# Opening stage of a pre-norm graph attention kernel rebuilt: x per head, weights in 512-column pieces, Wout scaled per head, two adjacency buffers

## The chip, the cores and the metric

The kernel runs on one core of a Trainium2 chip. The metric is the device time of one execution in microseconds (us), lower is better. The core has five engines that run their own instruction streams and wait for each other on semaphores: TensorE (PE), VectorE (DVE), ScalarE (ACT), GpSimd (POOL) and SyncE (SP, here only an issuer of DMAs), and 16 DMA engines.

## The reference

```
h  = relu(layernorm(x))                    # x: 2048 x 256, f32, eps 1e-5
q  = (h @ Wq).reshape(8, 2048, 256)        # Wq, Wk, Wv: 256 x 2048
k, v likewise
a  = q @ k^T / 16 + adj + adj              # per head; adj: 2048 x 2048, mostly zeros
a  = where(adj == 0, -1e6, a); a = softmax(a); a = where(adj == 0, 0, a)
out = (a @ v).transpose(1, 0, 2).reshape(2048, 2048) @ Wout     # Wout: 2048 x 256
y  = x + out
```

The reshape doesn't split columns into heads: head h consists of rows 256 h to 256 h + 255 of the projection, each cut into 8 pieces of 256 columns, so a head needs only 256 rows of h, but all columns of the weights, and only 256 rows of Wout.

## The kernel before

Each f32 operand of a product is split into a high and a low f16 part, and a product is three matmuls (high x high, high x low, low x high). ScalarE writes the high part (a scaled copy), VectorE the low one (scaled value minus high part). Weights are scaled by a power of two found from their largest magnitude: VectorE takes the maximum per partition (`w_max`, L584), GpSimd reduces over partitions (L253), VectorE makes the scale (`scale_of`, L602 to L605).

Opening. SP loads all of x, Wq, Wk, Wout, Wv and x again. VectorE takes statistics of all 16 row tiles of x (L575, L578), ScalarE the square root (L428), VectorE refines and normalizes 16 tiles (L595), TensorE turns them (L311), ScalarE and VectorE split them (L440, L619), and the weights are split each in one instruction of 4096 elements a partition (L432, L609). Wout is split whole and written to DRAM (L260); each head reads its 256 rows back (L287).

A head then has four parts: projections of q and k (`project_qk`), of v and the fold of Wout into v (`project_v`: kinds V and F, 16 banks), and 16 tiles of 128 query rows. All of these use four PSUM banks in turn; a bank is a unit: TensorE fills it, ScalarE copies the high part (L456), VectorE the remainder (L631, L633), and that frees the bank. For a tile, TensorE makes the scores (`scores`, L377 to L379, 24 matmuls of 512 columns), VectorE adds the bias and takes maxima in two passes (`softmax_shift`, L717, each frees two banks), then the row maximum and the shift (L722, L725), ScalarE the exponential (L460, L463) and the high part p_hi (L471), VectorE or in the first head GpSimd the low part p_lo (L733, L272), SP transposes both by DMA (L209, L214) into pT, VectorE makes denominator and reciprocal (`split_p`, L735, L738), TensorE multiplies by vw (`apply`, L387, L389, 16 matmuls each of 512 and of 256 columns) and VectorE adds to y (`update_y`, L747, L750). TensorE's order is scores of tile t + 2, then apply of tile t. There is one buffer each for p_hi and p_lo, so ScalarE may write p_hi of a tile only when both transposes of the tile before have landed.

In the first head each tile's adjacency rows are also loaded (`load_raw`, L221, into `raw`, one buffer), masked (`mask_tile`, L667), scaled (L449), combined (`bias_tile`, L675) and stored to DRAM (L267), from where later heads load them.

All order is written by hand: each engine runs its instructions as written, and a wait holds all that is behind it.

Of the kernel before, what the change touches and what calls it, by code (L numbers as in the profile page):

```python
# [6 lines left out]
def preln_graph_attention(nc, x, adj, wq, wk, wv, wout, out):  # L23
# [7 lines left out]
    P = 128  # L31
# [17 lines left out]

# [3 lines left out]
    out_t = out.rearrange("(u r c) d -> c u r d", u=2, c=H)  # L53

    bias_dram = nc.dram_tensor("bias_dram", [T // 2, 2, P, N], f32, kind="Internal").ap()
    wo_dram = nc.dram_tensor("wo_dram", [P, 2, T, D], f16, kind="Internal").ap()

    ctx = ExitStack()
    with ctx:
# [3 lines left out]
        def sem(name):  # L63
# [3 lines left out]
        w_hi = [sb(f"w{n}_hi", [P, KC, H * D], f16) for n in "qkv"]  # L67
        w_lo = [sb(f"w{n}_lo", [P, KC, H * D], f16) for n in "qkv"]
        wo = sb("wo", [P, 2, KC, D], f16)
        xT_hi = sb("xT_hi", [P, KC, N], f16)  # L70
        xT_lo = sb("xT_lo", [P, KC, N], f16)
        qT = sb("qT", [P, 2, KC, N], f16)
        kT_f = sb("kT", [P, KC * N], f32)
        kT = kT_f.bitcast(f16)[:, :].rearrange("p (s k n) -> p s k n", s=2, k=KC)
        x_nat = kT_f[:, :].rearrange("p (t d) -> p t d", d=D)
# [6 lines left out]
        p_raw = sb("p_raw", [P, 2 * N], f32)  # L82
        p_hi = p_raw.bitcast(f16)[:, 0:N]
        p_lo = p_raw.bitcast(f16)[:, N:2 * N]
        raw = p_raw[:, N:2 * N]
        pT = sb("pT", [P, 2, 2, T, P], f16)
        mask = sb("mask", [P, N], mybir.dt.uint8)
        ident = sb("ident", [P, P], f32)
        stats = sb("stats", [P, T, 6], f32)
        mv = sb("mv", [P, T, 2], f32)  # L90
        var_e = sb("var_e", [P, T], f32)
        std = sb("std", [P, T], f32)
        rstd = sb("rstd", [P, T], f32)
        newton = sb("newton", [P, T], f32)
        wmax = sb("wmax", [P, 4], f32)
        wall = sb("wall", [P, 4], f32)
        wscale = sb("wscale", [P, 4], f32)
# [5 lines left out]
        s_out = sb("s_out", [P, 1], f32)  # L103
        s_out_inv = sb("s_out_inv", [P, 1], f32)
# [9 lines left out]
        denom = sb("denom", [P, 2], f32)  # L114
        rdenom = sb("rdenom", [P, T], f32)


        stage = [vw_f[:, :], a[:, :, :].rearrange("p u n -> p (u n)"),
                 bias[:, :, :].rearrange("p u n -> p (u n)"), p_raw[:, :]]
        wo_split = pT[:, :, :, :, :].rearrange("p u s t n -> p u (s t n)")  # L120
        split_hi = [w[:, :, :].rearrange("p k n -> p (k n)") for w in w_hi] + [wo_split[:, 0, :]]
        split_lo = [w[:, :, :].rearrange("p k n -> p (k n)") for w in w_lo] + [wo_split[:, 1, :]]


        work = ctx.enter_context(nc.psum_tensor("work", [P, 4, BANK], f32))
        turn = ctx.enter_context(nc.psum_tensor("turn", [P, 2, BANK], f32))
        yps = ctx.enter_context(nc.psum_tensor("yps", [P, 2, BANK], f32))


        x_loaded = [sem(f"x_loaded{q}") for q in range(4)]  # L130
        w_loaded = [sem(f"w_loaded{n}") for n in "qkvo"]
        xres_loaded = sem("xres_loaded")
        ident_set = sem("ident_set")
        wmax_ready = sem("wmax_ready")
        wall_ready = sem("wall_ready")
        wscale_ready = sem("wscale_ready")
        w_hi_ready = sem("w_hi_ready")
        w_split = [sem(f"w_split{n}") for n in "qkvo"]
        small = sem("small")
        var_ready = sem("var_ready")  # L140
        std_ready = sem("std_ready")
# [4 lines left out]
        wo_stored = sem("wo_stored")  # L146
        wo_loaded = sem("wo_loaded")
# [9 lines left out]
        denom_summed = sem("denom_summed")  # L157
        rdenom_ready = sem("rdenom_ready")
        turn_steps = sem("turn_steps")
        y_filled = sem("y_filled")  # L160
        y_free = sem("y_free")
        y_chain = sem("y_chain")
        y_final = sem("y_final")
        raw_loaded = sem("raw_loaded")
# [8 lines left out]


        QK = 2 * KC * CP
# [6 lines left out]

        block = ctx.enter_context(nc.Block())


        @block.sync
        def _(sp):
            for q in range(4):
                sp.dma_start(x_nat[:, 4 * q:4 * q + 4, :], x[4 * P * q:4 * P * q + 4 * P, :]
                             .rearrange("(t p) d -> p t d", p=P)).then_inc(x_loaded[q], 16)  # L190
            for n, w in ((0, wq), (1, wk), (3, wout), (2, wv)):
                if n == 3:
                    sp.dma_start(stage[3].rearrange("p (t d) -> p t d", d=D),
                                 w.rearrange("(t p) d -> p t d", p=P)).then_inc(w_loaded[3], 16)
# [230 lines left out]
        def _(act):  # L425
# [407 lines left out]
```

## Time and profile before

| | |
|---|---|
| median of 3 runs | 1840.6 us (1837.66 to 1842.02) |
| span of the profiled execution (first to last instruction) | 1838.0 us |
| what lies around the span, by the median | 2.6 us |
| TensorE, VectorE, ScalarE, GpSimd busy | 1709.7, 1103.1, 775.9, 102.2 us |
| DMA moved | 304.4 MB |

A busy engine isn't one at its peak: matmuls overlap, and the duration shown of one is longer than its step. A stage is read by who waits for whom in it. "PEclk" is the clock that TensorE was granted, as a share of 2.4 GHz, where 1.2 GHz is the only other level.

### The profile page before, as it was taken

Reading aid. Unit: us, or ns where it says so; the run is one execution under the profiler, and the core shown is the slowest. Engines: PE = TensorE matmul, PEld = TensorE weight load, DVE = VectorE, ACT = ScalarE, POOL = GpSimd, SP = SyncE. Lnnn points to the kernel's source line nnn. Section 1 sums busy time; section 2 is a strip of 40 time slices with the busy share of each in tenths; the row PEclk is TensorE's granted clock in tenths of the full one; section 3 lists DMA queues with packets and bytes.
Section 4 is the critical chain, followed back from the end, with each engine's and each line's share of the span. In section 5 each row is a group of like instructions: output and inputs, shape, how many; then the busy total and the mean of one; then the engine's idle time right before and its main releaser. Section 6 shows DMA issues by size and latency. Waiting matters only on the chain.

```text
span 1838.0 us, 29993 instructions
## 1 busy us (share of the span) xinstructions
PE 1709.7 (93%) x10272; PEld 1007.2 (55%) x10272; DVE 1103.1 (60%) x1839; ACT 775.9 (42%) x799; POOL 102.2 (6%) x69
## 2 busy tenths in 40 slices
PE   1768888899999999999999999999999999999996
PEld 1554444665557555764557555675557655575553
DVE  7856676356565566556565566655565566555664
ACT  2446666243444434433434434434433434433442
POOL 0213333100000000000000000000000000000000
PEclk9889999999999999999999999999999999999999
DMA  7138888348882688538883588727784488836884
GB/s 274 60 103 232 240 240 237 89 128 198 205 195 57 165 193 197 136 84 196 205 196 78 143 195 194 181 51 185 203 198 99 120 196 196 203 67 149 220 213 104
DMA packets 561860, 304.40 MB, mean 166 GB/s; under 512 B 535344, under 2 KB 541488, under 8 KB 542512
## 3 DMA queue, kind: packets, MB, share of 16 engines
q1 hardware_dynamic: 541856, 163.61, 43.7%
q10 hardware_dynamic: 16128, 117.45, 18.3%
q0 software_dynamic: 3856, 23.07, 3.4%
q8 instruction: 13, 0.21, 0.0%
q14 instruction: 7, 0.06, 0.0%
HBM read 148.90 MB, written 20.97 MB: 92 GB/s over the span
## 4 chain that ended last, share of the span: by engine, by line
PE 67%; issue 16%; DVE 7%; ACT 5%; DMA 2%; POOL 1%; ACTq 0%; DVEq 0%; SPq 0%; POOLq 0%
PE yps L387 18%; PE work L377 9%; PE yps L389 9%; PE work L379 9%; PE work L378 9%; PE work L322 4%; PE work L324 4%; PE work L323 3%; ACT p_raw L471 3%; PE work L335 1%; DMA pT<-p_raw 1%; PE work L337 1%; PE work L336 1%; DVE a L717 1%; DVE p_raw L733 1%
## 5 line engine op out<-in xcount | busy, mean ns | idle before, releaser
L387 PE MATMUL yps<-vw,pT 128*128 128x512 f16 x2048 | 684.8, 384 | 39.7 <-DMA pT<-p_raw 39.6
L389 PE MATMUL yps<-vw,pT 128*128 128x256 f16 x2048 | 564.2, 275 | 0.0
L460 ACT ACTIVATE a<-a,shift,kappa 128x2048 f32<-128x2048 f32 x128 | 268.0, 2094 | 672.8 <-DVE shift L725 672.8
L733 DVE TENSOR_TENSOR p_raw<-a,p_raw 128x2048 f16<-128x2048 f32 x112 | 256.7, 2292 | 369.3 <-ACT p_raw L471 369.3
L377 PE MATMUL work<-kT,qT 128*128 128x512 f16 x1024 | 390.4, 381 | 17.6 <-DVE kT L631 7.6
L378 PE MATMUL work<-kT,qT 128*128 128x512 f16 x1024 | 389.6, 380 | 0.0
L379 PE MATMUL work<-kT,qT 128*128 128x512 f16 x1024 | 389.4, 380 | 0.0
L387 PEld LDWEIGHTS yps<-vw,pT 128*128 128x128 f16 x2048 | 202.4, 99 | 291.7 <-issue 40.6
L717 DVE CUSTOM_DVE_ANT_0 a<-work,bias 128x1024 f32<-128x1024 f32 x256 | 304.4, 1222 | 70.0 <-PE work L379 40.0
L471 ACT ACTIVATE p_raw<-a 128x2048 f16<-128x2048 f32 x128 | 244.5, 1910 | 64.5 <-DMA pT<-p_raw 50.0
L389 PEld LDWEIGHTS yps<-vw,pT 128*128 128x128 f16 x2048 | 202.3, 99 | 35.7
L377 PEld LDWEIGHTS work<-kT,qT 128*128 (+1 forms) x1024 | 100.2, 98 | 155.9 <-issue 38.3
L379 PEld LDWEIGHTS work<-kT,qT 128*128 (+1 forms) x1024 | 100.5, 98 | 121.7 <-issue 1.6
L378 PEld LDWEIGHTS work<-kT,qT 128*128 (+1 forms) x1024 | 100.5, 98 | 107.6 <-issue 1.1
L747 DVE SCALAR_TENSOR_TENSOR y<-yps,rdenom,y 128x256 f32 (+1 forms) x128 | 61.9, 483 | 81.8 <-PE yps L389 76.0
L456 ACT ACTIVATE vT<-work 128x512 f16<-128x512 f32 x64 | 37.1, 594 | 106.8 <-PE work L324 106.8
L335 PE MATMUL work<-wo,vT 128*128 128x256 f16 x256 | 70.7, 276 | 11.7 <-DVE vw L633 11.7
L322 PE MATMUL work<-xT_hi,wv_hi 128*128 (+1 forms) x256 | 70.7, 276 | 6.4 <-DVE half_max L717 6.1
L322 PE MATMUL work<-xT_hi,wq_hi 128*128 (+1 forms) x256 | 71.8, 281 | 5.0 <-DVE qT L631 3.2
L272 POOL TENSOR_TENSOR p_raw<-a,p_raw 128x2048 f16<-128x2048 f32 x16 | 65.5, 4092 | 147.0 <-ACT p_raw L471 147.0
L323 PE MATMUL work<-xT_lo,wq_hi 128*128 (+1 forms) x256 | 71.8, 280 | 0.0
L324 PE MATMUL work<-xT_hi,wq_lo 128*128 (+1 forms) x256 | 71.7, 280 | 0.0
(96 smaller groups left out, 1624.6 us busy)
## 6 DMA issues: line engine op xcount, KB each, us to landing
bias<-bias_dram ACTq DMA_DIRECT2D x112, 1024.0 KB, 4.9
p_raw<-in_adj_dram SPq DMA_DIRECT2D x16, 1024.0 KB, 5.0
bias_dram<-bias POOLq DMA_DIRECT2D x16, 1024.0 KB, 4.7
pT<-p_raw SPq DMA_TRANSPOSE x256, 4.5
kT<-in_x_dram SPq DMA_DIRECT2D x4, 512.0 KB, 6.1
vw<-in_L_gnn_Wq_dram SPq DMA_DIRECT2D x1, 2048.0 KB, 13.2
a<-in_L_gnn_Wk_dram SPq DMA_DIRECT2D x1, 2048.0 KB, 17.7
p_raw<-in_L_gnn_Wout_dram SPq DMA_DIRECT2D x1, 2048.0 KB, 23.0
```

The source lines that it names most:

```text
L322: pe.matmul(o, hi, xT_hi[:, k, ds(x0, R)], start=(k == 0), stop=False)
L323: pe.matmul(o, hi, xT_lo[:, k, ds(x0, R)], start=False, stop=False)
L324: last = pe.matmul(o, lo, xT_hi[:, k, ds(x0, R)], start=False, stop=(k == KC - 1))
L377: pe.matmul(work[:, b, :], hi, kT[:, 0, k, cols], start=(k == 0), stop=False)
L378: pe.matmul(work[:, b, :], hi, kT[:, 1, k, cols], start=False, stop=False)
L379: last = pe.matmul(work[:, b, :], lo, kT[:, 0, k, cols], start=False, stop=(k == KC - 1))
L387: pe.matmul(yps[:, u, :], pT[:, u, 0, m, :], vw[:, m, :, :].rearrange("p s d -> p (s d)"), start=(m == 0), stop=False)
L389: last = pe.matmul(yps[:, u, D:2 * D], pT[:, u, 1, m, :], vw[:, m, 0, :], start=False, stop=(m == T - 1))
L460: act.activation(a[:, u, :], a[:, u, :], ACT.Exp, bias=shift[:, u:u + 1], scale=kappa[:, 0:1], accum_out=row_sum[:, u:u + 1])
L471: act.activation(p_hi, a[:, u, :], ACT.Copy).then_inc(p_hi_ready, 1)
L717: dve.tensor_tensor_reduce(a[:, u, cols], work[:, 2 * half:2 * half + 2, :].rearrange("p b n -> p (b n)"), bias[:, u, cols], 1.0, MASKED, ...
L733: dve.tensor_tensor(p_lo, a[:, u, :], p_hi, ALU.subtract).then_inc(p_split, 1)
```

## The change

- x is prepared per head, 256 rows, one head ahead: head 0 in the opening, head h + 1 inside head h. VectorE takes statistics and Wout's maximum after the fourth tile of the loop, normalizes and makes Wout's scale after the sixth, takes the low parts after the tenth; TensorE turns (4 transposes) after the eighth; ScalarE writes the high parts there. GpSimd loads the next rows and makes the row scales, by a power of -0.5 and two Newton steps: ten small instructions, each waiting for the one before.
- Wq, Wk and Wv arrive in four pieces of 512 columns and are scaled, split and projected piece by piece. For Wk and Wv the maximum is taken by ScalarE as a largest sum of squares. Wv uses pT as its stage.
- Wout is loaded and scaled per head; its scale goes into the reciprocal of the denominator by a new instruction, and the multiplications of y at the start and the end go.
- The adjacency rows have two buffers of their own, and their loads another place on SP.
- ScalarE has no square root any more.

The core of the diff:

```diff
-            for t in range(T):
-                if t % 4 == 0:
-                    dve.wait_ge(x_loaded[t // 4], 16)
-                last = dve.bn_stats(stats[:, t, :], x_nat[:, t, :])
...
+            def row_scales(g):
+                pool.wait_ge(x_mv, g + 1)
+                pool.sem_inc(pool_steps, 1)
+                base = LN_STEPS * g
+                pool.tensor_scalar(var_e[:, :], mv[:, :, 1], EPS, None, ALU.add).then_inc(ln_steps, 1)
+                pool.wait_ge(ln_steps, base + 1)
+                pool.tensor_tensor(rstd[:, :], var_e[:, :], minus_half[:, :], ALU.pow).then_inc(ln_steps, 1)
...
+            def squares(n, s):
+                act.wait_ge(w_loaded[n][s], 16)
+                act.activation(w_hi[n][:, piece(s)], stage[n][:, piece(s)], ACT.Square,
+                               accum_out=wmax[:, n, s:s + 1]).then_inc(wmax_ready[n], 1)
...
-                dve.reciprocal(rdenom[:, ds(t, 1)], denom[:, u:u + 1]).then_inc(rdenom_ready, 1)
+                dve.reciprocal(rden[:, u:u + 1], denom[:, u:u + 1]).then_inc(rden_ready, 1)
+                dve.wait_ge(rden_ready, g + 1)
+                dve.tensor_tensor(rdenom[:, ds(t, 1)], rden[:, u:u + 1], s_out_inv[:, ds(h, 1)], ALU.mult
+                                  ).then_inc(rdenom_ready, 1)
...
-                if last:
-                    dve.wait_ge(y_free, g + 3)
-                    dve.tensor_scalar(yt, yt, s_out_inv[:, 0:1], None, ALU.mult).then_inc(y_final, 1)
...
+                    loop(h, 0, 2, first)
+                    row_stats(h + 1)
+                    wo_max(h + 1)
+                    loop(h, 2, 3, first)
+                    normalize(h + 1)
+                    wo_scale(h + 1)
+                    loop(h, 3, 5, first)
+                    x_low(h + 1)
+                    wo_low(h + 1)
+                    loop(h, 5, T // 2 - 1, first)
```

VectorE at the end of a tile in heads 1 to 7, before (p_raw holds p_hi and p_lo; "ISA" and REGISTER_ALU rows without operands only compute or wait):

```order
L733 TENSOR_TENSOR p_raw<-a,p_raw 128x2048 [waits p_hi_ready]
L735 ISA [waits denom_ready]
L735 SCALAR_TENSOR_TENSOR denom<-mask_exp,n_masked,row_sum 128x1
L738 REGISTER_ALU [waits denom_summed]
L738 RECIPROCAL rdenom<-denom 128x1
L713 ISA
L715 ISA [waits bias_loaded0]
L717 ISA a,half_max<-work,bias 128x1024 [waits bank_filled]
```

and in the change (p_sp holds p_hi and p_lo):

```order
L836 TENSOR_TENSOR p_sp<-a,p_sp 128x2048 [waits p_hi_ready]
L838 ISA [waits denom_ready]
L838 SCALAR_TENSOR_TENSOR denom<-mask_exp,n_masked,row_sum 128x1
L841 RECIPROCAL rden<-denom 128x1 [waits denom_summed]
L843 ISA [waits rden_ready]
L843 TENSOR_TENSOR rdenom<-rden,s_out_inv 128x1
L817 ISA
L819 ISA [waits bias_loaded0]
L821 ISA a,half_max<-work,bias 128x1024 [waits bank_filled]
```

L843 is new, with its wait, and stands between the reciprocal and the first score pass.

SP in the loop of the first head, one tile, before:

```order
L221 ISA [waits adj_scaled,mask_made]
L221 DMA p_raw<-in_adj_dram 128x2048
L204 REGISTER_ALU
L207 REGISTER_ALU [waits p_hi_ready]
L209 DMA_TRANSPOSE pT<-p_raw 128x16x128 [waits y_filled]
L214 DMA_TRANSPOSE pT<-p_raw 128x16x128 [waits p_split]
```

and in the change:

```order
L207 REGISTER_ALU [waits p_hi_ready]
L209 DMA_TRANSPOSE pT<-p_sp 128x16x128 [waits y_filled]
L199 REGISTER_ALU
L194 ISA [waits adj_scaled,mask_made]
L194 DMA raw<-in_adj_dram 128x2048
L214 DMA_TRANSPOSE pT<-p_sp 128x16x128 [waits p_split]
```

The load of an adjacency tile moved from ahead of the high part's transpose to between the two transposes.

VectorE in the opening of the change, from its first weight piece on:

```order
L725 TENSOR_REDUCE wmax<-vw 128x1 [waits w_loadedq0]
L689 TENSOR_SCALAR x_nat<-x_nat,mv,rstd 128x256 [waits rstd_ready]
L689 TENSOR_SCALAR x_nat<-x_nat,mv,rstd 128x256
L725 TENSOR_REDUCE wmax<-vw 128x1 [waits w_loadedq1]
L725 TENSOR_REDUCE wmax<-vw 128x1 [waits w_loadedq2]
L725 TENSOR_REDUCE wmax<-vw 128x1 [waits w_loadedq3]
L694 SCALAR_TENSOR_TENSOR xT<-turn,xT 128x512 [waits xT_hi_ready]
L732 TENSOR_REDUCE wscale<-wall 128x1 [waits wall_readyq]
```

Three of the four maxima stand behind the wait for the row scales of GpSimd.

## Rows read from the trace of the kernel before

**Rows 1.** The page: chain that ended last, share of the span by engine

```profile
PE 67%; issue 16%; DVE 7%; ACT 5%; DMA 2%; POOL 1%; ACTq 0%; DVEq 0%; SPq 0%; POOLq 0%
```

**Rows 2.** Windows: stretch, its length, busy time per engine, clock, DMA share, GB/s

```profile
62.00:98.00 36.00, 19.24 (x121) 12.67 (x120) 31.21 (x40) 16.03 (x12) 13.18 (x5) 0.82 0.33 118
98.00:118.00 20.00, 15.86 (x115) 12.61 (x116) 12.39 (x17) 10.15 (x14) 4.06 (x1) 0.84 0.34 90
...
158.40:315.30 156.90, 135.29 (x672) 67.56 (x672) 109.32 (x182) 98.42 (x60) 55.17 (x24) 0.94 0.88 242
...
400.00:1600.00 1200.00, 1188.32 (x7150) 692.12 (x7148) 707.09 (x1187) 487.96 (x532) 3.61 (x5) 1.00 0.67 164
```

**Rows 3.** Timeline of VectorE, opening: start, duration, instruction, idle before it

```profile
16.38 4.42 DVE L584 TENSOR_REDUCE wmax<-vw 128x1 f32<-128x4096 f32 x1 [2.16 <-DMA vw<-in_L_gnn_Wq_dram]
...
27.00 0.15 DVE L602 TENSOR_SCALAR wscale<-wall 128x1 f32<-128x1 f32 x1
...
32.54 0.15 DVE L602 TENSOR_SCALAR wscale<-wall 128x1 f32<-128x1 f32 x1 [0.49 <-POOL wall L253]
...
34.38 4.48 DVE L609 SCALAR_TENSOR_TENSOR wq_lo<-vw,wscale,wq_hi 128x4096 f16<-128x4096 f32 x1
```

**Rows 4.** Timeline of the other engines, opening

```profile
1.72 0.29 POOL L249 TENSOR_SCALAR_AFFINE_SELECT ident<-ident 128x128 f32<-128x128 f32 x1 [0.50 <-POOL ref_mask L247]
...
20.94 0.38 POOL L253 PARTITION_ALL_REDUCE wall<-wmax  x1 [18.94 <-DVE wmax L584]
...
23.36 1.94 PE L311 MATMUL turn<-ident,kT 128*128 128x128 f32 x8 [23.36 <-DVE kT L595]
...
48.95 0.39 PE L322 MATMUL work<-xT_hi,wq_hi 128*128 128x256 f16 x1 [1.81 <-DVE xT_lo L619]
...
65.53 3.71 ACT L432 ACTIVATE pT<-p_raw,wscale 128x4096 f16<-128x4096 f32 x1 [2.87 <-DVE wscale L605]
...
143.68 1.90 ACT L471 ACTIVATE p_raw<-a 128x2048 f16<-128x2048 f32 x1
```

**Rows 5.** Timelines of GpSimd, SP and ScalarE, two tiles of the first head

```profile
147.83 0.80 SPq L221 DMA_DIRECT2D p_raw<-in_adj_dram  x1
150.20 6.15 SPq L214 DMA_TRANSPOSE pT<-p_raw  x1
...
158.45 1.91 ACT L471 ACTIVATE p_raw<-a 128x2048 f16<-128x2048 f32 x1 [0.26 <-DMA pT<-p_raw]
...
238.77 4.07 POOL L272 TENSOR_TENSOR p_raw<-a,p_raw 128x2048 f16<-128x2048 f32 x1 [8.42 <-ACT p_raw L471]
...
242.94 4.27 SPq L214 DMA_TRANSPOSE pT<-p_raw  x1
...
249.94 1.91 ACT L471 ACTIVATE p_raw<-a 128x2048 f16<-128x2048 f32 x1 [3.11 <-DMA pT<-p_raw]
```

**Rows 6.** Waits from 600 to 1600 us: total, times, longest

```profile
ACT a L460 <- DVE shift L725: 453.7, 74, 6.5
DVE p_raw L733 <- ACT p_raw L471: 263.7, 78, 4.5
...
DVE a L717 <- issue: 20.3, 70, 0.4
```

**Rows 7.** Timeline of VectorE and TensorE, two tiles of head 1

```profile
528.53 0.21 DVE L735 SCALAR_TENSOR_TENSOR denom<-mask_exp,n_masked,row_sum 128x1 f32<-128x1 f32 x1
528.87 0.16 DVE L738 RECIPROCAL rdenom<-denom 128x1 f32 x1
529.45 1.23 DVE L717 CUSTOM_DVE_ANT_0 a<-work,bias 128x1024 f32<-128x1024 f32 x1 [0.41 <-issue]
...
530.83 0.39 PE L377 MATMUL work<-kT,qT 128*128 128x512 f16 x1
...
539.83 1.22 DVE L717 CUSTOM_DVE_ANT_0 a<-work,bias 128x1024 f32<-128x1024 f32 x1 [0.16 <-issue]
```

**Rows 8.** Timeline of VectorE, last tile

```profile
1830.56 0.35 DVE L754 TENSOR_SCALAR y<-y,s_out_inv 128x256 f32<-128x256 f32 x1
```

More of the change, by code:

```diff
@@ L227, in _ @@
[L227 to L236 removed]
+            sp.dma_start(x_nat[:, :, :], x_rows[0]).then_inc(x_loaded, 16)
@@ L391, in apply, with pairs @@
                 last.then_inc(y_filled, 1)
-            def head(h, last):
-                with pe.Fori(0, T // 2 - 1) as i:
+            def pairs(h, start, end):
+                with pe.Fori(start, end) as i:
                     for u in range(2):
@@ L397, in head @@
                         apply(h, i, u)
-                if not last:
+            def head(h, last):
+                if last:
+                    pairs(h, 0, T // 2 - 1)
+                else:
+                    pairs(h, 0, 4)
+                    turn_x(h + 1)
+                    pairs(h, 4, T // 2 - 1)
+                    pe.wait_ge(xT_split, h + 2)
                     project_qk_pair(h + 1, 0)
@@ L476, in load_bias, with units_first @@
                               ).then_inc(bias_loaded[u], 16)
+            def units_first(w, s):
+                for dc in range(KC):
+                    use = KC * (CP * w + s) + dc
+                    unit(use, (qT, kT)[w][:, 0, dc, BANK * s:BANK * s + BANK], work[:, use % 4, :], 1.0)
             def units_qk_pair(h, cp):
@@ L538, in head, with loop @@
+            def loop(h, start, end, first, last):
+                with act.Fori(start, end) as i:
+                    two_tiles(h, i, first, last)
+            def head(h, first, last):
+                if last:
+                    loop(h, 0, T // 2 - 2, first, last)
+                else:
+                    loop(h, 0, 4, first, last)
+                    x_hi(h + 1)
+                    wo_high(h + 1)
+                    loop(h, 4, T // 2 - 2, first, last)
                 two_tiles(h, T // 2 - 2, first, last)
@@ new lines, in _ @@
+            squares(2, 2)
+            units_first(1, 2)
+            squares(2, 3)
+            units_first(1, 3)
+            act.wait_ge(scales_ready, 1)
+            bias_tile(0, 0, 0)
+            w_high(2, 0)
+            w_high(2, 1)
+            exp(0, 0, 0)
+            wo_high(0)
+            units_v(0, VF[0:1])
+            w_high(2, 2)
+            units_v(0, VF[1:2])
+            w_high(2, 3)
+            split_p(0, 0, 0, 0)
+            units_v(0, VF[2:4])
+            bias_tile(1, 1, 0)
@@ L553, in _ @@
+            units_v(0, VF[4:])
+            exp(0, 1, 1)
+            bias_tile(2, 0, 1)
+            split_p(0, 1, 0, 1)
             head(0, True, False)
@@ L634, in unit, with units_first @@
                                              op1=ALU.subtract).then_inc(bank_free, 1)
+            def units_first(w, s):
+                dst = (qT, kT)[w]
+                for dc in range(KC):
+                    use = KC * (CP * w + s) + dc
+                    cols = slice(BANK * s, BANK * s + BANK)
+                    unit(use + 1, dst[:, 1, dc, cols], work[:, use % 4, :], dst[:, 0, dc, cols], 1.0)
             def units_qk_pair(h, cp):
@@ L799, in _ @@
-            dve.wait_ge(y_chain, 1)
+                    start_head(h + 1, first)
+            row_stats(0)
+            largest(0, 0)
+            normalize(0)
+            for s in range(1, CP):
+                largest(0, s)
+            x_low(0)
+            scale_of(0, False)
+            w_low(0, 0)
+            w_low(0, 1)
+            units_first(0, 0)
+            w_low(0, 2)
+            units_first(0, 1)
+            w_low(0, 3)
+            scale_of(1, True)
+            dve.wait_ge(wscale_ready[1], 1)
```

620 lines of the change are left out of this document (367 added, 253 removed).

## The prediction

> **What bounds the kernel now.** I read the chain first, then the windows, then the timelines of the three stages that they set apart. The chain that ended last is 67% TensorE [rows 1], which hides that each stage has a different bound.
>
> Opening, up to the second tile's high part (143.68 us, ScalarE's L471 [rows 4]; called p_hi(1) below, and I use it as the milestone). TensorE's first projection starts at 48.95 [rows 4]: VectorE has first to treat all of x and to wait for 2 MB of Wq. From 62 to 98 VectorE is busy 31.2 of 36 us and TensorE 19.2, with a granted clock of 0.82; from 98 to 118 it is 0.84 [rows 2]. So VectorE, in its written order, paces this stage.
>
> First head, 158.4 to 315.3: VectorE 109 and TensorE 135 of 157 us, the DMA engines 0.88 [rows 2]. Here a ring through one buffer paces: ScalarE writes p_hi, GpSimd makes p_lo (4.07 us [rows 5]), SP transposes p_lo, and the next p_hi may not be written before that has landed. Issue 242.94, next p_hi 249.94: 7.0 us [rows 5]. 1.9 + 4.1 + 7.0 and two handovers is 13.1 us a tile, and the stretch, cut to begin and end with a start of p_hi twelve tiles apart, gives 156.9 / 12 = 13.1.
>
> Heads 1 to 7: from 400 to 1600 TensorE is busy 1188 of 1200 us at clock 1.00 [rows 2], which looks like the bound. The waits say otherwise. VectorE's score pass L717 waits for "issue" alone, 20.3 us in 70 times; ScalarE's exp waits for VectorE's shift, and VectorE's p_lo for ScalarE's p_hi, about 75 times each [rows 6]. Nobody in that ring waits for TensorE: two passes, row maximum, shift, exp, p_hi, p_lo, denominator and reciprocal, passes again. Two starts of it are 529.45 and 539.83, 10.4 us apart [rows 7]. TensorE's scores begin at 530.83, just after VectorE's pass that began at 529.45 has freed their banks [rows 7]. TensorE's own work for a tile, at 2.4 GHz, is 24 x 512 columns and 16 x (512 + 256), 10.24 us, so it has only some 0.15 us to spare. A longer ring costs its full length there; more TensorE work does not, up to that margin.
>
> **The change, part by part.**
>
> 1. *Opening.* VectorE needs 256 rows of x, not 2048. A pass over one piece of weights (1024 elements a partition) is a quarter of 4.4: 1.14 for the maximum, 1.2 for the low part (4.48 / 4, and a fixed part) [rows 3]; ScalarE's high part is 0.95 (3.71 / 4) [rows 4]. Wq stood in SBUF at 16.4 behind 2 MB of x [rows 3]; behind 0.25 MB I put its last piece at about 10. Statistics are then ready at 5. GpSimd's ten dependent steps of the row scales have no row; the nearest is a dependent step there of 0.50 + 0.29 us (L249 behind L247 [rows 4]), the lower end a dependent step of VectorE, 0.34 (528.53 to 528.87 [rows 7]). I take 0.6, since these operands are tiny: 6 us, rstd at 11, and VectorE stands behind it with three maxima queued. Then normalize 0.7, three maxima 3.4, reduce and handover 0.5 (VectorE waited 0.49 for the second one [rows 3]), scale 1.1, high part 1.0, low part 1.2: first projection at 19.5 (16 to 25), against 48.95.
>  From there I walked the four queues in their new order. VectorE has 11 low parts (13), 32 unit remainders (19), 2 scales and constants (5), two masks (4.6), two bias tiles (5.4), two score passes (6), Wout (2): 55 us of work. It isn't dense: Wk's scale holds ScalarE for 3 us, ScalarE's bias tiles of 4 us stand ahead of units twice, the last four folds wait behind the second bias tile. My walk gives the Q and K units done 28 us after the first projection, the first shift at 38, the last fold at 65, the second shift at 71 and p_hi(1) at 78. Some 30 handovers that it counts at nothing add 3, stretches at half clock 3: p_hi(1) at 103.5, against 143.68. **-40** (-50 to -30).
>
> 2. *First head.* The raw tile's load now stands on SP between the two transposes, where it stood ahead of the high one. Its 1 MB then lies in front of p_lo's transpose. One tile of the old kernel has this order: raw issued 147.83, p_lo 150.20, next p_hi 158.45, 8.25 us, against 7.0 [rows 5]. The second raw buffer frees nothing on the ring, as masks and scalings already stood ahead of it. So +1.0 (0.4 to 1.5, since that tile also had other contention) for 11 tiles (2 to 12; tile 1 had the order already): **+11** (+4 to +17).
>
> 3. *Ring of heads 1 to 7.* Since Wout has a scale per head, split_p now ends with a multiplication of the reciprocal by s_out_inv, that waits for it. It stands before the score pass. Queued behind it: the passes of the next tile, and for these wait ScalarE's exp and TensorE's banks. The dependent step denominator to reciprocal takes 0.34 (528.53 to 528.87), reciprocal to pass 0.58 or 0.33 [rows 7]. The register work that stood between the first two has partly moved past the reciprocal, so I take 0.25 a tile (0.16, its bare length, to 0.34). 14 tiles x 7 heads = 98: **+24.5** (+15 to +33). Nothing covers it, by the reading above.
>
> 4. *Preparation inside heads.* Per head VectorE gets statistics and Wout's maximum (1.8), normalize and scale (2.3), two low parts (1.3), each at a loop's end, ahead of p_lo, where it waits 263.7 / 78 = 3.4 us a tile [rows 6]. ScalarE gets 1.2 us where it waits 453.7 / 74 = 6.1. Cost nothing; each microsecond beyond its cover would cost 6. TensorE gets four transposes, 1.94 / 8 each = 1.0 [rows 4]. Scores (5.1 us from 530.83) are finished some 4 us before their pass at 539.83 [rows 7], and the new ring leaves TensorE some 0.4 idle a tile, so they are absorbed: +0.5 (0 to +6). GpSimd's two loads a head replace one.
>
> 5. *End.* The last tile's closing multiplication (0.35 [rows 8] and a handover) goes: -0.5.
>
> Sum: -40 + 11 + 24.5 + 0.5 - 0.5 = -4.5. Against the span of 1838.0 that is 1833.5; the median of the runs is 2.6 above the span, so **1836**. This kernel's timing can tell about 0.2% (3.7 us) from no change; the forecast is faster by 0.25%, at the edge of that.
>
> **Rivals.**
>
> A. As forecast: own range 1827 to 1846, by the ends of the three large terms taken together as independent. Chance 0.50.
>
> B. The added VectorE step is free, because TensorE (10.24 and its gaps, against a ring of 10.4) is the true pacer of the heads. For it speaks TensorE's 99% [rows 2]; against, that L717 never waits for it [rows 6]. Then 1836 - 24.5 = 1811. Chance 0.14.
>
> C. The load between the transposes is free, since DMA shares are 0.88 in either order and the 8.25 was that tile's own. 1836 - 11 = 1825. Chance 0.10.
>
> D. Slower: TensorE stays at 1.2 GHz in the new opening, fed piece by piece. The old one ran at a clock of 0.82 and 0.84 from 62 to 118 with work of 19 in 36 us [rows 2]. The 192 matmuls of 256 columns of V and folds take 20.5 us at 2.4 GHz and 41 at 1.2; with the projections of Q and K too, 82 and scores of 10 for each of two tiles make TensorE the bound. The mild form (V and folds, part of it hidden behind ScalarE) is +13, 1849, the full one some +35, 1871. It decides once p_hi(1) comes later than 108. Chance 0.16.
>  The Trainium skill, page "TensorE: Matmul & The Clock Gate", section "Loop structure matters more than you think", says that waits between bursts of matmuls return the array to the low clock. The trace's 62 to 118 agrees; by that rule this rival's +13 or more would come.
>
> E. The first cross-partition reduce is slow once. In the old kernel GpSimd starts it at 20.94, and VectorE takes the result only at 27.00, since it was busy [rows 3, 4]; the second took 0.5. Up to 6 us could lie hidden there, and in the new order they would stand in front of the first projection: 1842. Chance 0.10.
>  The Trainium skill, "GPSIMD Engine Reference", section "Instruction dispatch", states about 6 us for the first call of freshly loaded code on GpSimd, with no instruction in the profile; no row here shows it. By it the time would be rival E's.
>
> **How the numbers follow.** Faster by over 0.2% (under 1836.9): B 0.14, C 0.09, and of A 0.27, together 0.50. Within 0.2%: A 0.17, C 0.01, D 0.02, E 0.06, 0.26. Slower: A 0.06, D 0.14, E 0.04, 0.24. The range 1815 to 1852 leaves out most of B and the worse half of D.
>
> **What would show it.** First projection near 19.5 and p_hi(1) near 103; GpSimd's chain of ten near 6 us. From p_hi(2) to p_hi(14) about 168 us, not 156.9. In heads 1 to 7 tiles like the one above 10.65 apart instead of 10.4, with the multiplication between reciprocal and pass, a head some 3.5 longer than now, and TensorE's busy share below its 99%. VectorE still waiting for p_hi in the tiles with preparation. Wrong would make it: a clock near 0.8 beyond 60 us, a wait of more than 0.5 us of L717 for TensorE, or preparation that outlasts its cover.

## The result and the profile after

The changed kernel takes 1855.7 us (median of 4 runs, 1853.5 to 1859.6) where the old one, run beside it, takes 1839.6: ratio 1.009, 95% interval 1.0075 to 1.0106. It is slower by 0.9%; forecast were 1836 and a range up to 1852. The profiled execution has a span of 1852.0 against 1838.0, +14.0.

The chain that ended last, by engine, from the page of the changed kernel:

```profile
issue 36%; PE 26%; DVE 16%; ACT 15%; ACTq 2%; DMA 2%; POOL 2%; DVEq 1%; POOLq 0%; SPq 0%
```

Before, TensorE held 67% of it [rows 1]. Now the chain runs through the ring of VectorE and ScalarE and the issue times between its small steps.

Windows of the opening, of twelve tiles of the first head, and of heads 1 to 7 (stretch, length, busy time of PE, PEld, DVE, ACT, POOL, then clock, DMA share, GB/s):

```profile
0.00:100.00 100.00, 59.91 (x446) 44.89 (x447) 63.37 (x114) 52.32 (x69) 10.80 (x25) 0.98 0.48 163
...
126.80:309.70 182.90, 140.84 (x676) 69.66 (x676) 113.06 (x201) 98.91 (x62) 58.31 (x35) 0.91 0.76 202
...
400.00:1600.00 1200.00, 1179.36 (x7095) 687.89 (x7093) 734.45 (x1347) 490.27 (x540) 27.53 (x76) 1.00 0.66 163
```

The twelve tiles of the first head take 182.9 us for nearly the same work that took 156.9 [rows 2], and the DMA share falls from 0.88 to 0.76: the DMA engines are not more loaded, they stand still longer. In the heads TensorE's share falls from 99.0% to 98.3%. The opening keeps a clock of 0.98; in the first head it is 0.91, against 0.94 before [rows 2], where TensorE is busy for 77% of the time and the ring, not TensorE, sets the pace.

ScalarE's starts of p_hi (L535, L471 before) in the first head of the change, some of the 16:

```profile
106.29 1.90 ACT L535 ACTIVATE p_sp<-a 128x2048 f16<-128x2048 f32 x1
126.77 1.91 ACT L535 ACTIVATE p_sp<-a 128x2048 f16<-128x2048 f32 x1 [8.13 <-DMA pT<-p_sp]
141.96 1.91 ACT L535 ACTIVATE p_sp<-a 128x2048 f16<-128x2048 f32 x1 [7.10 <-DMA pT<-p_sp]
...
186.91 1.91 ACT L535 ACTIVATE p_sp<-a 128x2048 f16<-128x2048 f32 x1 [5.26 <-DMA pT<-p_sp]
206.66 1.91 ACT L535 ACTIVATE p_sp<-a 128x2048 f16<-128x2048 f32 x1 [11.66 <-DMA pT<-p_sp]
...
309.71 1.91 ACT L535 ACTIVATE p_sp<-a 128x2048 f16<-128x2048 f32 x1 [5.13 <-DMA pT<-p_sp]
326.89 1.91 ACT L535 ACTIVATE p_sp<-a 128x2048 f16<-128x2048 f32 x1 [12.78 <-DMA pT<-p_sp]
```

The bill, by these milestones (p_hi of tile 1, 2, 14, 15 and of tile 1 of head 1, tiles counted from 0, in us from the start):

| | before | after | stretch: before, after, difference |
|---|---|---|---|
| p_hi(1) | 143.68 | 106.29 | -37.4 |
| p_hi(2) | 158.45 | 126.77 | 14.8, 20.5, +5.7 |
| p_hi(14) | 315.36 | 309.71 | 156.9, 182.9, +26.0 |
| p_hi(15) | 332.20 | 326.89 | 16.8, 17.2, +0.4 |
| p_hi(1) of head 1 | 397.95 | 392.87 | 65.8, 66.0, +0.2 |
| end | 1838.0 | 1852.0 | 1440.1, 1459.1, +19.1 |

p_hi(1) belongs to one execution of each kernel: in the runs below that leave the opening as changed it lies between 105.4 and 109.0. So the opening gave about what was forecast, the heads took somewhat less than forecast, and the first head took three times its forecast: +32.1 instead of +11.

One tile of the first head, GpSimd, SP and ScalarE:

```profile
237.19 1.91 ACT L535 ACTIVATE p_sp<-a 128x2048 f16<-128x2048 f32 x1 [5.98 <-DMA pT<-p_sp]
239.19 4.07 POOL L318 TENSOR_TENSOR p_sp<-a,p_sp 128x2048 f16<-128x2048 f32 x1 [11.05 <-ACT p_sp L535]
240.94 1.00 SPq L194 DMA_DIRECT2D raw<-in_adj_dram  x1
243.22 0.58 POOL L313 DMA_DIRECT2D bias_dram<-bias  x1
243.36 6.40 SPq L214 DMA_TRANSPOSE pT<-p_sp  x1
251.42 1.91 ACT L535 ACTIVATE p_sp<-a 128x2048 f16<-128x2048 f32 x1 [5.07 <-DMA pT<-p_sp]
```

From the issue of the low transpose to the next p_hi it is 8.06 us here and up to 9.5 in other tiles; before it was 7.0 [rows 5]. The load was issued 2.4 us ahead of the transpose. The packets in the trace show the order on the DMA engines: the load's run from 242.9 to 246.4, the store's from 246.0 to 248.9, the low transpose's from 247.2 to 250.9. In the tile of the old kernel in [rows 5] only the store (243.9 to 246.5) stood in front of the transpose (245.3 to 249.4), for the load was through at 239.9.

The opening, GpSimd, VectorE and TensorE:

```profile
1.15 0.10 POOL L259 MEMSET minus_half<- 128x2 f32 x1
...
12.29 0.28 POOL L261 TENSOR_SCALAR_AFFINE_SELECT ident<-ident 128x128 f32<-128x128 f32 x1 [11.04 <-issue]
12.66 0.25 POOL L269 TENSOR_SCALAR var_e<-mv 128x2 f32<-128x2 f32 x1
13.00 0.74 POOL L271 TENSOR_TENSOR rstd<-var_e,minus_half 128x2 f32<-128x2 f32 x1
...
15.96 0.20 POOL L281 TENSOR_TENSOR rstd<-rstd,newton 128x2 f32<-128x2 f32 x1
...
24.16 0.38 POOL L308 PARTITION_ALL_REDUCE wall<-wmax  x1 [8.01 <-issue]
...
28.10 0.37 PE L375 MATMUL work<-xT,wq_hi 128*128 128x256 f16 x1 [9.94 <-issue]
```

GpSimd stands still for 11.04 and 8.01 us with "issue" as the only reason, which means that the profile shows nothing that it waited for; before, the affine_select ran at 1.72 [rows 4].

VectorE at the end of a tile in head 2, and three of its waits from 600 to 1600 (total, times, longest):

```profile
644.03 0.21 DVE L838 SCALAR_TENSOR_TENSOR denom<-mask_exp,n_masked,row_sum 128x1 f32<-128x1 f32 x1
644.28 0.16 DVE L841 RECIPROCAL rden<-denom 128x1 f32<-128x1 f32 x1
644.57 0.16 DVE L843 TENSOR_TENSOR rdenom<-rden,s_out_inv 128x1 f32 x1
644.90 1.22 DVE L821 CUSTOM_DVE_ANT_0 a<-work,bias 128x1024 f32<-128x1024 f32 x1 [0.18 <-issue]
```

```profile
DVE p_sp L836 <- ACT p_sp L535: 239.7, 77, 4.5
DVE a L821 <- PE work L439: 25.6, 18, 1.6
DVE a L821 <- issue: 19.1, 64, 0.4
```

The added multiplication stands between reciprocal and pass, 0.29 behind the one and 0.33 ahead of the other. In most tiles the pass still waits for "issue" alone, as in [rows 6]. It also waits for TensorE, up to 1.6 us, in the first two tiles of each head. The old kernel has the same row, which [rows 6] leaves out:

```profile
DVE a L717 <- PE work L379: 25.6, 18, 1.6
```

So these waits are no effect of the change.

### The profile page after: what moved, and what is told of

The parts are those of the page before. It is cut to its first block, busy times and chain, and to the rows that moved or that the text cites. A ratio compares the mean times of both kernels' runs of the same rounds, so it can differ in the third digit from the quotient of the medians.

```text
span 1852.0 us, 30222 instructions
## 1 busy us (share of the span) xinstructions
PE 1709.4 (92%) x10272; PEld 1003.3 (54%) x10272; DVE 1108.5 (60%) x2011; ACT 783.6 (42%) x829; POOL 122.0 (7%) x161
## 3 DMA queue, kind: packets, MB, share of 16 engines
q1 hardware_dynamic: 540672, 159.94, 43.6%
## 4 chain that ended last, share of the span: by engine, by line
issue 36%; PE 26%; DVE 16%; ACT 15%; ACTq 2%; DMA 2%; POOL 2%; DVEq 1%; POOLq 0%; SPq 0%
ACT p_sp L535 11%; DVE a L821 6%; PE yps L446 4%; PE work L375 3%; PE work L377 3%; PE work L376 3%; DVE p_sp L836 3%; PE yps L448 2%; PE work L437 2%; PE work L439 2%; PE work L438 2%; ACTq L538 2%; ACT a L526 2%; DMA pT<-p_sp 2%; DVE row_max L826 1%
## 5 line engine op out<-in xcount | busy, mean ns | idle before, releaser
L836 DVE TENSOR_TENSOR p_sp<-a,p_sp 128x2048 f16<-128x2048 f32 x112 | 256.7, 2292 | 350.1 <-ACT p_sp L535 350.1
L437 PE MATMUL work<-kT,qT 128*128 128x512 f16 x1024 | 388.8, 380 | 19.8 <-DVE half_max L821 14.4
L535 ACT ACTIVATE p_sp<-a 128x2048 f16<-128x2048 f32 x128 | 244.5, 1910 | 113.7 <-DMA pT<-p_sp 99.2
L387 PE MATMUL work<-wo,vT 128*128 128x256 f16 x256 | 70.7, 276 | 15.1 <-DVE vw L754 12.0
L375 PE MATMUL work<-xT,wq_hi 128*128 128x256 f16 x256 | 70.7, 276 | 9.9 <-issue 9.9
L318 POOL TENSOR_TENSOR p_sp<-a,p_sp 128x2048 f16<-128x2048 f32 x16 | 65.8, 4113 | 176.8 <-ACT p_sp L535 170.0
L375 PE MATMUL work<-xT,wv_hi 128*128 128x256 f16 x256 | 69.8, 273 | 2.7 <-DVE half_max L821 2.7
L375 PE MATMUL work<-xT,wk_hi 128*128 128x256 f16 x256 | 69.8, 273 | 2.7 <-DVE wk_lo L745 2.7
L376 PE MATMUL work<-xT,wq_hi 128*128 128x256 f16 x256 | 70.6, 276 | 0.0
## 6 DMA issues: line engine op xcount, KB each, us to landing
pT<-in_L_gnn_Wv_dram SPq DMA_DIRECT2D x4, 512.0 KB, 13.1
```

Source lines behind the costliest of these rows:

```text
L375: pe.matmul(o, hi, xT[:, 0, k, :], start=(k == 0), stop=False)
L376: pe.matmul(o, hi, xT[:, 1, k, :], start=False, stop=False)
L387: pe.matmul(o, hi, wo[:, 0, k, :], start=(k == 0), stop=False)
L437: pe.matmul(work[:, b, :], hi, kT[:, 0, k, cols], start=(k == 0), stop=False)
L535: act.activation(p_hi, a[:, u, :], ACT.Copy).then_inc(p_hi_ready, 1)
L836: dve.tensor_tensor(p_lo, a[:, u, :], p_hi, ALU.subtract).then_inc(p_split, 1)
```

## The experiments

Each is the changed kernel with the edit shown, unless it says otherwise. Times are medians, with the old kernel at 1839.1 to 1839.9 beside them; stretches are read from the profiled execution.

**The load's place on SP, undone in the change.**

```diff
-                turn_hi(*counts[0], 0)
                 load_raw(j + 1, 1, 2 * j + 2)
+                turn_hi(*counts[0], 0)
                 turn_lo(counts[0][0], 0)
```

(the same for the other tile of the loop and for tile 12, 11 tiles in all.)

> The changed kernel with one thing undone: in the loop of the first head SP issues the load of an adjacency tile ahead of the high part's transpose again (11 tiles); two raw buffers, all else as changed. The changed kernel takes 1855.7 us by median; in its first head the starts of p_hi are 15.2 us apart, in the old kernel 13.1. Theory 1 (the load's place on SP makes the whole difference of 2.2 us a tile): p_hi 13.1 to 13.3 apart, -23 us, 1833. Theory 2 (the place is worth the 1.0 us a tile that the prediction gave it, the rest is from the two buffers, which let the load start earlier, or from GpSimd): p_hi 14.2 apart, -11, 1845. Theory 3 (the place is worth nothing): 1856.

Measured: 1839.1 us, ratio to the old kernel 0.9998 (0.9989 to 1.0008), -16.6 against the change. A tile of it:

```profile
223.82 0.35 SPq L194 DMA_DIRECT2D raw<-in_adj_dram  x1
226.33 1.91 ACT L535 ACTIVATE p_sp<-a 128x2048 f16<-128x2048 f32 x1 [2.76 <-DMA pT<-p_sp]
...
232.49 5.31 SPq L214 DMA_TRANSPOSE pT<-p_sp  x1
...
239.35 1.91 ACT L535 ACTIVATE p_sp<-a 128x2048 f16<-128x2048 f32 x1 [3.48 <-DMA pT<-p_sp]
```

p_hi 13.0 to 13.1 apart in nine of the tiles, where the change has 15.0 in the like tiles, with two raw buffers and GpSimd as changed: theory 1 by the tile. The total fell short of its -23, for two reasons. The tile with GpSimd's reduction (below) took 22.4 us instead of 19.8; two of the runs below that leave the load where the change put it have 22.0 and 22.6 there, so this isn't the load's doing alone. And the step to p_hi(14) took 16.2 instead of 13.4: ScalarE's load of a bias tile for head 1, whose packets run from 290.6 to 293.8, started before the low transpose (last data packet 291.2) had ended, and p_hi came at 294.66. That the one held the other is read from this order and wasn't tested.

**The load's place, made in the old kernel** (`turn_hi` ahead of `load_raw` in the loop).

> The old kernel (1839.6 us) with the load of an adjacency tile put between the two transposes in the loop of the first head, 12 tiles, one raw buffer as it was. Theory 1: p_hi 15.2 apart instead of 13.1, +25, 1864. Theory 2: +12, 1852. Theory 3: no change, 1840; then the two buffers or GpSimd make the difference.

Measured: 1861.5, ratio 1.0122 (1.0105 to 1.0139), +21.6. Twelve tiles from p_hi(2) to p_hi(14) take 178.4 us, 14.87 each, against 13.07: +1.8 a tile. In a tile of it the old kernel's order is seen broken:

```profile
237.36 0.94 SPq L221 DMA_DIRECT2D p_raw<-in_adj_dram  x1
...
239.44 6.72 SPq L214 DMA_TRANSPOSE pT<-p_raw  x1
248.19 1.91 ACT L471 ACTIVATE p_raw<-a 128x2048 f16<-128x2048 f32 x1 [0.30 <-DMA pT<-p_raw]
```

8.75 us from issue to p_hi instead of 7.0. The place is worth 1.8 us a tile in the old kernel and 1.9 in an undisturbed tile of the change, not 1.0, and it costs this in a kernel that has neither the two buffers nor the rest of the change. Theory 2 and 3 are out. The 2.2 of theory 1 was a mean with the tile of the reduction in it.

**The multiplication behind the passes** (from `split_p` to the start of `update_y`, all heads; the lines below go, and stand again in `update_y`).

```diff
-                dve.wait_ge(rden_ready, g + 1)
-                dve.tensor_tensor(rdenom[:, ds(t, 1)], rden[:, u:u + 1], s_out_inv[:, ds(h, 1)], ALU.mult
-                                  ).then_inc(rdenom_ready, 1)
```

> The changed kernel with the multiplication of the reciprocal by s_out_inv moved behind the two score passes, to the start of update_y, in all heads. From the second tile of head 1 to the end the changed kernel takes 1459.1 us, the old one 1440.1. Theory of the ring (the added step is paid in full, 0.2 to 0.25 us a tile, 98 tiles): that stretch 1440, in all -19 to -24, 1832 to 1837. Rival (TensorE paces the heads, and the 19 us come from the preparation that now stands inside them, 2.7 us a head): no change, 1856.

Measured: 1826.7, ratio 0.9927 (0.9911 to 0.9944), -29.0 against the change; the stretch of heads 1431.5 us. VectorE in it:

```profile
651.33 0.21 DVE L838 SCALAR_TENSOR_TENSOR denom<-mask_exp,n_masked,row_sum 128x1 f32<-128x1 f32 x1
651.58 0.16 DVE L841 RECIPROCAL rden<-denom 128x1 f32<-128x1 f32 x1
651.91 1.23 DVE L821 CUSTOM_DVE_ANT_0 a<-work,bias 128x1024 f32<-128x1024 f32 x1 [0.17 <-issue]
```

The pass follows the reciprocal by 0.33 instead of 0.62. The stretch falls by 27.6 us, 0.28 for each of 98 tiles, and ends 8.6 below the old kernel's. The ring theory holds and the step was worth more than the 19 us by which the heads had grown: in the change the denominator and reciprocal follow each other by 0.25 instead of 0.34 [rows 7], which had given some of it back. 0.09 in 98 tiles is 8.8 us, all of the 8.6 by which the heads are now shorter than the old ones, so little is left for the preparation inside the heads to have cost.

**Row scales on VectorE.** GpSimd's ten steps became 15 on VectorE (a shift for the first guess and three Newton steps), in front of `normalize`.

> The changed kernel with the row scales made by VectorE (15 dependent steps, by a bit trick and three Newton steps) instead of GpSimd (10 steps with a power) in all heads, so that GpSimd has no arithmetic but p_lo. In the changed kernel GpSimd stands still from 1.25 to 12.29 us, from 20.3 (its inputs are there) to 24.16, and twice by some 6 us around the reduction at 188.40 in the first head. Theory P (these stalls come from the row scales' arithmetic between reductions, code that GpSimd has to fetch at each change of kind): the affine_select at 1.7 as in the old kernel, the first reduction without a wait, first projection at 18 to 20 instead of 28.1, about -9 in the opening and -5 in the first head, less what VectorE's 4.5 us chain costs in the heads where it waits only 3.4 a tile (0 to +7): 1842 to 1849. Rival Q (the stalls are of the reduction itself, or of the start): the first reduction at 20 or later all the same, first projection over 24, -4 at most: 1852 to 1858.

Measured: 1868.6, ratio 1.0166 (1.0145 to 1.0187), +12.9 against the change. GpSimd's affine_select came at 12.56 and its first reduction at 20.23 all the same, so theory P fell: the stalls don't hang on the row scales' code. Rival Q had the stalls right and the total, 1852 to 1858, wrong. First projection 24.16, p_hi(1) 4.1 earlier. But the heads took 1479.2 us, +20.1: the chain, 4.7 us long, stands in six heads, 3.3 us each, all of it in the one tile that normalizes (14.1 us instead of 10.9). The cover for preparation is real but thin; my 0 to +7 for it was too low.

The stalls' cause shows in the sequencer's records of the trace. Ahead of each stall, in every kernel, stand two instructions of reconfiguration, MODIFY_POOL_CONFIG, of at most 0.08 us each (time of the second, then time and kind of GpSimd's next operation):

```
before  MODIFY_POOL_CONFIG   1.64 -> affine_select   1.72
before  MODIFY_POOL_CONFIG   2.01 -> reduction      20.94
change  MODIFY_POOL_CONFIG   1.50 -> affine_select  12.29
change  MODIFY_POOL_CONFIG  16.60 -> reduction      24.16
change  MODIFY_POOL_CONFIG 435.64 -> row scales    435.73
change  MODIFY_POOL_CONFIG 864.67 -> row scales    871.75
change  MODIFY_POOL_CONFIG 875.77 -> reduction     881.42
```

A change from arithmetic to the reduction over partitions or back costs 5.6 to 8.5 us from the reconfiguration on (once 9.4, in the run with the store ahead). Where arithmetic follows arithmetic, as at 435.64, or in this run from 600 us on reduction follows reduction, the same pair stands there and costs 0.1. The old kernel had the switch too, but its reduction had to wait for VectorE's maximum of Wq until 20.8 in any case.

**GpSimd left in its arithmetic state** (one multiplication of a 128x2 tile by 1 behind its last reduction).

> The changed kernel with one tiny multiplication added on GpSimd behind its last reduction over partitions, at 1500 us and more, where GpSimd is idle. It changes no value. In the changed kernel the row ahead of GpSimd's affine_select is 10.8 us of standing still, in the old one none, and in both the same reconfiguration stands ahead of it; the old kernel's GpSimd ends with arithmetic, the changed one's with a reduction. Theory S (the reconfiguration costs nothing if GpSimd was left in that state by the execution before, and some 7 to 11 us if not): affine_select at 1.7, row scales ready at 8.6 instead of 16.2, first reduction at 16.1 instead of 24.16, first projection at 20 to 21 instead of 28.1, so -7 to -8 us: 1848. Rival (the 10.8 us are a fetch of the longer program or a wait for the DMA engines, which the loads of weights fill): nothing moves, 1856.

Measured: 1847.8, ratio 1.0041 (1.002 to 1.0061), -7.9 against the change:

```profile
1.74 0.29 POOL L261 TENSOR_SCALAR_AFFINE_SELECT ident<-ident 128x128 f32<-128x128 f32 x1 [0.49 <-POOL minus_half L259]
...
8.49 0.19 POOL L281 TENSOR_TENSOR rstd<-rstd,newton 128x2 f32<-128x2 f32 x1
...
17.42 0.39 POOL L308 PARTITION_ALL_REDUCE wall<-wmax  x1 [8.74 <-issue]
...
21.36 0.37 PE L376 MATMUL work<-xT,wq_hi 128*128 128x256 f16 x1 [10.68 <-issue]
```

Theory S holds: an instruction at the end of one execution takes 10.6 us out of the start of the next. The first projection moved from 28.10 to 21.36. All fourteen traces agree: in the five kernels whose GpSimd ends with arithmetic the affine_select follows its reconfiguration by 0.1 us, in the nine that end with a reduction by 8.8 to 11.1.

**Wout's reduction for head 1 late.**

> The changed kernel with the Wout reduction for head 1 moved from the middle of the first head behind GpSimd's last p_lo of it, and with Wout's scale, high and low parts for head 1 moved to the start of head 1. Theory: GpSimd's two switches (6.2 us ahead of the reduction at 188.40, 6.8 behind it) held p_lo of that tile from 188.9 to 195.54, and p_hi came 19.8 us after the one before instead of 15: -5 us, 1851; the start of head 1 may give 1 back, 1851 to 1852. Rival (that tile was late for its loads of x and Wout or for the DMA engines): 1856.

Measured: 1855.3, ratio 1.008 (1.0064 to 1.0097): nothing gained. The tile did come 15.1 us after the one before instead of 19.8, so the switches are what held it. But p_hi(15) to p_hi(1) of head 1 takes 70.1 us instead of 66.0: the switch now stood in front of Wout's folds. In this execution p_hi(1) also came 2.7 later, for no reason that the record shows. Mechanism right, sum wrong.

**Denominator, reciprocal and multiplication behind the passes** in heads 1 to 7.

> The changed kernel with the denominator, the reciprocal and the multiplication of a tile all moved behind the two score passes of the next tile in heads 1 to 7; the first head as changed. Moving the multiplication alone brought the changed kernel from 1855.7 to 1826.7, 0.3 us for each of 98 tiles, and the pairs of tiles from 21.5 to 20.9 us. Theory of the ring (every dependent step between p_lo and the passes is paid until TensorE's own 10.24 us a tile is reached): the denominator and reciprocal are 0.34 + 0.3 us more, of which only some 0.2 a tile are left above 10.24, so pairs of 20.5 to 20.6 us and 1790 to 1805. Rival (TensorE with its gaps is the bound from 20.8 on): 1820 to 1827.

Measured: 1821.9, ratio 0.9902 (0.9885 to 0.9918), only 4.8 below the multiplication alone. A head's first tiles come 9.7 us apart, below TensorE's own 10.24, which can't last; later ones come 9.7 to 10.9 apart, and from a head's last p_hi to the next head's first it is 43.6 instead of 39.5. The first of these two waits from 600 to 1600 came to 15.1 us in 4 times in the changed kernel:

```profile
DVE y L855 <- PE yps L448: 152.2, 64, 3.9
DVE p_sp L836 <- ACT p_sp L535: 91.3, 49, 4.5
```

VectorE now waits for TensorE, which from 400 to 1600 is busy for 99.4%. The stretch of heads is 1425.1 us, 6.4 shorter than with the multiplication moved, and no more was left above TensorE's bound. My 1790 to 1805 took every tile to have 0.2 us to give; the rival was right.

**The store ahead of p_lo** on GpSimd, from the third tile on.

> The changed kernel with GpSimd's store of each combined adjacency tile (1 MB, from the third pair on tiles of the first head) issued ahead of its p_lo instead of behind it, 4 us earlier, so that it no longer starts together with the low part's transpose. Theory D (what makes the low transpose late in the first head is the megabytes that lie in front of it in the DMA engines, by 2.1 us for the adjacency load, and as much for the store): p_hi 13.2 apart instead of 15.2 in 11 tiles, -20, 1836. Rival (only what stands ahead of it in SP's own queue holds it): no change, 1856. Also possible: half of it, -10, if the store and the load, now side by side, slow each other.

Measured: 1840.7 (1835.9 to 1849.6, wider than the others), ratio 1.0008 (0.9993 to 1.0023), -15.0. In its profile, whose span of 1848.0 is near the worst of its runs, p_hi comes by turns some 12.0 and some 15.5 us apart, 27.1 in the tile with the switches. Theory D by half: what starts beside the low transpose counts, whichever queue it is from. One of the long tiles, whose p_hi starts at 224.46:

```profile
227.78 0.58 POOL L313 DMA_DIRECT2D bias_dram<-bias  x1 [9.21 <-DVE bias L786]
228.71 4.10 POOL L318 TENSOR_TENSOR p_sp<-a,p_sp 128x2048 f16<-128x2048 f32 x1 [0.36 <-issue]
```

Here the store waits for VectorE's bias tile and, standing ahead of p_lo on GpSimd, holds it: p_lo starts 4.25 us behind p_hi instead of 2.0, and the store's packets mix with the load's (230.3 to 236.2) in front of the low transpose. In the short tile behind it the store is issued together with p_hi, 2 us ahead of p_lo. That explains the long tiles; why they come by turns isn't shown.

**Load and store both ahead.**

> The changed kernel with both edits of the first head: SP loads the adjacency tile ahead of the high part's transpose (as in the run with the load ahead, 1839.1 us, p_hi 13.05 apart) and GpSimd stores the combined tile ahead of p_lo (as in the run with the store ahead, 1840.7 us, p_hi by turns 12.0 and 15.5 apart). Theory D (the low transpose is late by whatever megabytes start with it or shortly before): with neither near it all tiles come 12.0 apart, -12 us against the load ahead alone, 1827. Rival (the 16 DMA engines are full with some 11.6 us of work a tile, and load and store, now both ahead, meet the high transpose instead): 13.0 to 13.5 apart, 1838 to 1842.

Measured: 1830.1, ratio 0.9956 (0.9939 to 0.9972), -9 against the load alone; tiles 10.4 to 16.7 apart, and 25.6 in the tile with the switches. Nearer to theory D, unevenly.

**GpSimd's loads for head 1 early** (`load_rows(1)` ahead of `two_tiles(0)`).

> The changed kernel with GpSimd's loads of x and Wout for head 1 issued before the first p_lo instead of behind the first two tiles, at about 75 us instead of 117, when the DMA engines are nearly idle. Theory L (these loads, 2 x 256 KB, lie with the adjacency load and the store in front of the low transpose of tile 1, and make the step from the second to the third p_hi 20.5 us instead of 14.8 in the old kernel): that step 16 to 17 us, -4, 1852. Rival (the step is long for the load between the transposes and the store alone): 20 us, 1856.

Measured: 1850.8, ratio 1.0067 (1.005 to 1.0084), -4.8. The step from p_hi(1) to p_hi(2) fell from 20.5 to 14.0, p_hi(1) came 2.3 later, so p_hi(2) was 4.1 earlier. Theory L holds: the +5.7 of that step are these loads. In the change they are issued just behind the low transpose, not ahead of it (Wout's follows x's by 0.7):

```profile
112.81 5.96 SPq L214 DMA_TRANSPOSE pT<-p_sp  x1
113.24 0.76 POOL L298 DMA_DIRECT2D x_nat<-in_x_dram  x1
```

Their packets run from 118.8 to 125.3, among those of the low transpose, 116.4 to 125.9. The 2.3 us probably come from GpSimd's switch back to arithmetic, which now stands behind the loads: the first p_lo starts at 80.96 instead of 74.39.

**All together**, and **the same without the store ahead**. In these the Wout maximum and reduction of head 1 moved into the opening, between the first two p_lo.

> All that the runs so far point to in one kernel: adjacency load ahead of the high transpose, store ahead of p_lo, GpSimd left in its arithmetic state at the end, the Wout maximum and reduction of head 1 taken in the opening while GpSimd is idle between its first two p_lo, loads for head 1 early, denominator, reciprocal and multiplication behind the passes. If the parts add: 1855.7 - 16.6 (load) - 33.8 (denominator) - 7.9 (end state) - 9.3 (the late tile of the first head, 22.4 instead of 13.1) - 4 (loads early) - 12 (store) = 1772. If TensorE, which the shorter ring brought to its bound, or the DMA engines take part of it back: 1780 to 1795.

> The same kernel without the store ahead of p_lo. By the parts 1784; if the store ahead is worth nothing beside the load ahead, the same as the one with it.

Measured: 1769.7, ratio to the old kernel 0.9628 (0.9612 to 0.9644), and 1785.5, 0.9709 (0.9688 to 0.9731). The sums forecast were 1772 and 1784: the parts add, within 2.3 us. The page's chain, and two tiles of the first head with all:

```profile
PE 81%; ACT 5%; issue 5%; DVE 5%; DMA 2%; POOL 1%; ACTq 0%; DVEq 0%; POOLq 0%; SPq 0%
```

```profile
201.18 1.91 ACT L543 ACTIVATE p_sp<-a 128x2048 f16<-128x2048 f32 x1 [0.33 <-DMA pT<-p_sp]
203.26 3.10 SPq L209 DMA_TRANSPOSE pT<-p_sp  x1
203.90 0.57 POOL L313 DMA_DIRECT2D bias_dram<-bias  x1 [7.59 <-DVE bias L790]
204.50 4.09 POOL L318 TENSOR_TENSOR p_sp<-a,p_sp 128x2048 f16<-128x2048 f32 x1
208.69 2.12 SPq L214 DMA_TRANSPOSE pT<-p_sp  x1
213.02 1.90 ACT L543 ACTIVATE p_sp<-a 128x2048 f16<-128x2048 f32 x1
```

From the low transpose's issue to the next p_hi it is 4.3 us, and this p_hi doesn't wait for the DMA. The load was issued at 201.09. Tiles come 12.1 us apart, and the chain is TensorE's for 81%.

## Why the prediction was wrong, point by point

1. *Opening, -40: the number right, in part by luck*, -37.4. Two errors met in it. The first projection came at 28.10, not 19.5 (16 to 25): GpSimd's ten steps took 3.5 us, not 6, and stood behind an 11 us switch that I had not priced, and the first reduction behind another. That is 8.6 us late. The walk from there to p_hi(1) took 78.2 us: the bare 78, without the 6 that I had put on for handovers and half clock, which gave 5.8 back.

2. *First head, +11: the step that failed.* "+1.0 (0.4 to 1.5 ...) for 11 tiles". Measured +32.1, in three parts. The mechanism of the first part was as forecast, its size was not; the other two had been put at nothing.
   - The load between the transposes: 1.9 a tile, some +21 for the 11 tiles. That the place does it is shown by the two runs that put the load back and forth. I had read 8.25 against 7.0 off one tile and then shaded it down to 1.0; in that same tile of the old kernel p_lo had also taken 4.45 instead of 4.07, and the whole step from p_hi to p_hi was 14.77 against 13.07, 1.7 more. The milestone would have said it; the interval between two rows that I picked did not.
   - +4.9 for GpSimd's switches ahead of and behind Wout's reduction. The run with that reduction late took 4.8 off these twelve tiles.
   - +5.7 for GpSimd's loads of x and Wout, which I had passed over with "two loads a head replace one": they run on the DMA engines together with the low transpose of tile 1.

3. *Ring of heads 1 to 7, +24.5: right*, +19.1 for the stretch, within 15 to 33, and 27.6 for the step by itself. *Rival B* (free) is out. A head takes 2.5 us more, not 3.5. Two readings were loose. The pass does wait for TensorE, in a head's first two tiles, so "never" was wrong; it changes nothing, since the waits are the same before and after. And the 10.4 us of one tile is the shorter of a pair: p_hi comes 10.38 and 10.69 apart by turns, 10.54 in the mean, so TensorE had 0.3 us a tile to spare and not 0.15. That is why the two runs that shortened this ring could go below the old kernel.

4. *Preparation hidden: right* for what the change puts there, as far as the run with the multiplication moved can tell. The longer VectorE chain shows where the cover ends.

5. *End*: too small to be seen by itself.

Rival C fell with 2. Rival D did not come: the clock is 0.98 over the first 100 us, with one stretch of 3.4 us at 1.2 GHz, from 72.6 us on, right behind 3.1 us in which TensorE stood still. The Trainium skill, page "TensorE: Matmul & The Clock Gate", section "Loop structure matters more than you think", warns that waits between matmuls bring the low clock; this one stretch agrees with it, but at half the clock 3.4 us can't have cost more than 1.7, against the rival's +13. Rival E named the right engine and nearly the right size, but took the slow call to be a thing of the first call. The Trainium skill, "GPSIMD Engine Reference", section "Instruction dispatch", gives about 6 us for freshly loaded code; the trace has 5.6 to 8.5 at every switch between the two kinds, and 10.8 at the start.

The signs: -37.4 + 32.1 + 0.2 + 19.1 = +14.0. Of the 18.5 us between this and the forecast of -4.5, the first head has 21.1, the opening 2.6, and the rest gives 5.2 back.

## What to carry to other kernels

Price a moved DMA by the whole period of the ring that it enters, milestone to milestone, and count everything that shares the DMA engines with the transfer that the ring waits for, from whichever queue, issued some microseconds ahead of it or just behind it: here the load cost 1.8 to 1.9 us a tile, the store 1.3 (1785.5 less 1769.7, over 12 tiles), and two small loads 5.7 us once. When a kernel's engine changes kind of work, look in the trace at what stands between its operations, at the start of the execution too, and ask what would be seen had it nothing to hide behind. A ring that another engine nearly fills gives back only what lies above that engine's own time, so work out that bound before adding up small steps.

## What the runs showed of the hardware

- GpSimd needs 5.6 to 8.5 us (once 9.4) to go from elementwise arithmetic to a reduction over partitions or back. It starts when the program reaches that place, also when the operation then waits for its input, so a wait ahead can hide it: in the old kernel the reconfiguration stands at 2.01, VectorE's maximum ends at 20.80 and the reduction starts at 20.94. The state outlives an execution: 8.8 to 11.1 us at the start, or 0.1, by what the last execution ended with.
- Ten dependent operations on 128x2 elements took 3.5 us on GpSimd, 0.27 to 0.39 a step and 0.82 for the power; on VectorE a dependent step took 0.31.
- 1 MB issued 2.4 us ahead of a transpose of 128x2048 f16 delayed what waited for it by 1.8 to 1.9 us a tile; with the load 7.6 and the store 4.8 us ahead of it, issue to next p_hi was 4.3 instead of 7.0 us.
